# A sigmoid autoencoder on one core: y of the second half is written where x lay, and y is stored in whole rows

## The chip, the cores and the metric

The kernel runs on one core of one Trainium2 chip. The metric is the time of one execution on the device in microseconds (us). Of each kernel the median of several runs is given. One execution was recorded by the hardware profiler, and all rows below are of that one.

## The reference: what is computed

```python
VOCAB, DIM, BATCH = 10202, 32, 512
h = sigmoid(x @ w + b)        # x: 512 x 10202, w: 10202 x 32, b: 32
y = sigmoid(h @ w.T)          # y: 512 x 10202
```

All of it is float32. x and y take 20.9 MB each and w takes 1.3 MB. On the host, x is padded to 10240 columns and laid out so that each of the 128 partitions reads its share in one run of bytes.

## The kernel before

The batch is worked on in two halves of 256 rows (`HALVES`), and each half in two tiles of 128 rows (`BTILES`, index b). For each half three things happen.

First x of the half is loaded into `x_sb`, 80 KB on each partition, in two chunks of 40 of the 80 blocks (L85). One chunk is 5120 KB: 128 rows of 40,960 bytes. `x_sb` is a single buffer, so a chunk of the second half may be loaded only when TensorE has used the same chunk of the first half (the wait on `x_used`, L84). TensorE multiplies the blocks (L133, 80 for each half, each recorded as two), VectorE copies the partial sums (L165), and TensorE adds the four groups (L140). ScalarE takes the sigmoid and writes h (L175).

Then TensorE computes the logits in 20 steps (`HALF_PAIRS`) of 1024 columns in PSUM, with four PSUM buffers (L150). ScalarE takes the sigmoid of each step and writes it to y in SBUF (L184). Ten steps make one tile of 128 rows, five strips of 2048 columns.

Last the tile is stored by SyncE (L94). In the kernel before, a tile leaves in two pieces (`PIECES`): strips 0 to 2, 24,576 bytes a row, and strips 3 and 4, 16,232 bytes a row. There are four tiles, so there are eight stores. `y_sb` holds one half, 80 KB on each partition. Before ScalarE writes a piece of the second half it therefore waits until the same piece of the first half has been stored (`y_stored`, four semaphores, one for each tile and piece).

The order is fixed by hand. SyncE's queue holds w, then the four chunks of x, then the stores of y, and SyncE waits before each issue on its own semaphore: a chunk of x for `x_used`, a store for `logits_free`, which ScalarE counts up after each step. All transfers go through this one queue, in this order. TensorE's program is a loop over the two halves. ScalarE's is written out.

Of the kernel before, what the change touches and what calls it, by code (L numbers as in the profile page):

```python
# [7 lines left out]
GROUPS = 4  # L8
BATCH, VOCAB = 512, 10202
HALVES = 2  # L10
HB = BATCH // HALVES
BTILES = HB // P
BANK = 512
STRIP = GROUPS * BANK
STRIPS = -(-VOCAB // STRIP)
BLOCKS = STRIPS * (BANK // P)
TILES = BLOCKS * GROUPS
CHUNKS = 2
CHUNK = TILES // CHUNKS
PAIR = 2  # L20
PAIRS = GROUPS // PAIR
PAIR_BUFFERS = 4
HALF_PAIRS = BTILES * STRIPS * PAIRS
PIECES = [(0, 3), (3, 5)]
assert CHUNK % GROUPS == 0 and HALF_PAIRS % PAIR_BUFFERS == 0

F32 = mybir.dt.float32
ALU = mybir.AluOpType
ACT = mybir.ActivationFunctionType


def autoencoder(nc, x, wb, y):
    with ExitStack() as ctx:  # L33
        def sb(name, shape, dt=F32):
            return ctx.enter_context(nc.sbuf_tensor(name, shape, dt))
# [4 lines left out]
        def sem(name):  # L40
            return ctx.enter_context(nc.semaphore(name))

        x_sb = sb("x_sb", [P, TILES * HB])
        y_sb = sb("y_sb", [P, BTILES, STRIPS * STRIP])
        wb_sb = sb("wb_sb", [P, TILES * D + 1])
        wT_sb = sb("wT_sb", [P, BLOCKS * P])
        partial_sb = sb("partial_sb", [P, HB])
# [7 lines left out]
        logits_ps = psum("logits_ps", [P, PAIR_BUFFERS, PAIR, BANK])  # L55
# [4 lines left out]
        x_loaded = [sem(f"x_loaded{c}") for c in range(CHUNKS)]  # L60
# [7 lines left out]
        h_ready = sem("h_ready")  # L68
        logits_ready = sem("logits_ready")
        logits_free = sem("logits_free")  # L70
        y_stored = [[sem(f"y_stored{b}{s}") for s in range(len(PIECES))] for b in range(BTILES)]

        MASK_STEPS = 1 + GROUPS
        TURNS = [(0, 2), (2, 4), (4, 5)]
# [3 lines left out]
        @block.sync  # L78
        def _(sp):
            sp.dma_start(wb_sb[:, :], wb[:, :]).then_inc(w_loaded, 16)  # L80
            for half in range(HALVES):
                for c in range(CHUNKS):
                    if half > 0:
                        sp.wait_ge(x_used, (half - 1) * CHUNKS + c + 1)  # L84
                    sp.dma_start(x_sb[:, c * CHUNK * HB:(c + 1) * CHUNK * HB],  # L85
                                 x[half, :, c * CHUNK * HB:(c + 1) * CHUNK * HB]).then_inc(x_loaded[c], 16)
            for half in range(HALVES):
                for b in range(BTILES):
                    for s, (first, last) in enumerate(PIECES):
                        begin, end = first * STRIP, min(last * STRIP, VOCAB)  # L90

                        sp.wait_ge(logits_free, PAIR_BUFFERS + half * HALF_PAIRS
                                   + (b * STRIPS + last) * PAIRS)
                        sp.dma_start(y[half, b, :, begin:end],  # L94
                                     y_sb[:, b, begin:end]).then_inc(y_stored[b][s], 16)
            for b in range(BTILES):
                for s in range(len(PIECES)):
                    sp.wait_ge(y_stored[b][s], 16 * HALVES)

        @block.gpsimd  # L100
        def _(pool):
# [13 lines left out]
        def _(pe):  # L115
# [10 lines left out]
            with pe.Fori(0, HALVES) as half:  # L126

                pe.wait_ge(logits_free, half * HALF_PAIRS + 1)
                for c in range(CHUNKS):
                    pe.wait_ge(x_loaded[c], half * 16 + 16)  # L130
                    for t in range(c * CHUNK, (c + 1) * CHUNK):
                        g = t % GROUPS
                        step = nc.tensor.matmul(partial_ps[g * D:(g + 1) * D, :],  # L133
                                                wb_sb[:, t * D:(t + 1) * D],
                                                x_sb[:, t * HB:(t + 1) * HB],
                                                start=t < GROUPS, stop=t >= TILES - GROUPS)
                    step.then_inc(x_used, 1)
# [29 lines left out]
        @block.scalar  # L167
        def _(act):
            act.sem_inc(logits_free, PAIR_BUFFERS)
            act.wait_ge(masks_step, MASK_STEPS)  # L170
            nc.scalar.activation(warm[:, :], join[:, 0:1], ACT.Sigmoid)  # L171
            act.wait_ge(w_loaded, 16)
            for half in range(HALVES):
                act.wait_ge(total_ready, half + 1)  # L174
                nc.scalar.activation(h_sb[:, :], total_ps, ACT.Sigmoid,  # L175
                                     bias=wb_sb[:, TILES * D:TILES * D + 1]).then_inc(h_ready, 1)
                for b in range(BTILES):
                    for s, (first, last) in enumerate(PIECES):
                        if half > 0:
                            act.wait_ge(y_stored[b][s], 16 * half)  # L180
                        for m in range(first * PAIRS, last * PAIRS):
                            n = b * STRIPS * PAIRS + m
                            act.wait_ge(logits_ready, half * HALF_PAIRS + n + 1)
                            nc.scalar.activation(  # L184
                                y_sb[:, b, m * PAIR * BANK:(m + 1) * PAIR * BANK],
                                logits_ps[:, n % PAIR_BUFFERS, :, :],
                                ACT.Sigmoid).then_inc(logits_free, 1)


# [29 lines left out]
```

## Time and profile before

| | |
|---|---|
| median of 3 runs | 109.42 us (109.37 to 109.46) |
| the profiled execution | 108.98 us |
| its span, first to last instruction | 107.0 us |
| TensorE matmul busy | 61.7 us, 58% of the span |
| ScalarE busy | 39.3 us, 37% |
| VectorE busy | 3.9 us, 4% |
| packets of the one data queue | 95.7% of the time of the 16 DMA engines |
| bytes moved | 43.21 MB, 404 GB/s over the span |

The time of an execution contains about 2.0 us around the span (108.98 against 107.0). A digit of the DMA row of the page is the mean busy share of the 16 DMA engines in one fortieth of the span, 2.7 us. A DMA's "us to landing" runs from SyncE's issue to the last of its sixteen completions, so it holds the time in which the transfer stands behind others in the queue. A window counts a packet's whole size and time in the window in which it starts; windows of a few us can therefore show a share above 1.

### The profile page before, as it was taken

The page shows a single profiled execution, that of the slowest core. Times are in us where ns is not written, and L with a number is a line of the kernel's source. Part 1 is how long each engine was busy: PE and PEld are TensorE (multiplying, and loading weights), DVE is VectorE, ACT ScalarE, POOL GpSimd, SP SyncE. Part 2 cuts the span into 40 slices and gives each one's busy share as a digit, 9 for nine tenths or more (in the row PEclk, how much of TensorE's full clock was granted, in tenths as well). Part 3 has the DMA queues.
Part 4 walks back from the last instruction along what each step waited for, and adds up shares of the span by engine and source line. Part 5 has one row for each costly group of instructions (what it writes and reads, how often), then busy time and mean ns, then how long its engine had stood idle before and what let it go on. Part 6 is the DMA issues. An engine that isn't in the chain of part 4 may idle for free.

```text
span 107.0 us, 1172 instructions
## 1 busy us (share of the span) xinstructions
PE 61.7 (58%) x504; PEld 27.3 (25%) x504; DVE 3.9 (4%) x5; ACT 39.3 (37%) x44; POOL 2.1 (2%) x11
## 2 busy tenths in 40 slices
PE   0068001994009977999999999699999900000000
PEld 0067000451004433333333564333333200000000
DVE  0007300000000010000000000100000000000000
ACT  4000000000000004999999500199999990000000
POOL 5200000000000000000000000000000000000000
PEclk9999955569965699999999999999999995555555
DMA  3999989997999889999959999999999999999980
GB/s 80 402 498 490 429 352 444 490 490 337 389 490 490 368 383 475 460 398 398 460 227 420 432 411 407 465 441 401 434 442 438 423 396 437 422 441 419 410 340 30
DMA packets 1874, 43.21 MB, mean 404 GB/s; under 512 B 208, under 2 KB 208, under 8 KB 208
## 3 DMA queue, kind: packets, MB, share of 16 engines
q1 hardware_dynamic: 1872, 43.18, 95.7%
q8 instruction: 2, 0.03, 0.1%
HBM read 22.28 MB, written 20.89 MB: 404 GB/s over the span
## 4 chain that ended last, share of the span: by engine, by line
PE 32%; DMA 28%; ACT 17%; issue 2%; ACTq 1%; DVE 1%; SPq 1%
DMA x_sb<-x 28%; ACT y_sb L184 16%; PE logits_ps L150 16%; PE logits_ps L133 15%; PE logits_ps L140 1%; ACT h_sb L175 1%; ACTq L33 1%; DVE partial_sb L165 1%; SPq L85 0%; SPq L80 0%; ACTq L174 0%
## 5 line engine op out<-in xcount | busy, mean ns | idle before, releaser
L184 ACT ACTIVATE y_sb<-logits_ps 128x1024 f32<-128x1024 f32 x40 | 36.9, 1125 | 2.5 <-PE logits_ps L150 2.5
L150 PE MATMUL logits_ps<-wT_sb,h_sb 32*128 32x512 f32 x160 | 33.9, 634 | 1.6 <-ACT h_sb L175 1.2
L133 PE MATMUL logits_ps<-x_sb,wb_sb 128*32 128x256 f32 x320 | 22.6, 450 | 14.9 <-DMA x_sb<-x 14.9
L133 PEld LDWEIGHTS logits_ps<-x_sb,wb_sb 128*32 128x32 f32 x320 | 11.5, 129 | 26.0 <-DMA x_sb<-x 15.6
L150 PEld LDWEIGHTS logits_ps<-wT_sb,h_sb 32*128 32x128 f32 x160 | 11.5, 183 | 23.1 <-ACT y_sb L184 20.6
L175 ACT ACTIVATE h_sb<-logits_ps,wb_sb 128x256 f32<-128x256 f32 x2 | 0.9, 474 | 44.2 <-PE logits_ps L140 44.2
L121 PE MATMUL logits_ps<-ident,wb_sb 128*128 128x128 f32 x20 | 3.9, 380 | 6.4 <-DMA wb_sb<-wb 6.4
L121 PEld LDWEIGHTS logits_ps<-ident,wb_sb 128*128 128x128 f32 x20 | 3.7, 207 | 6.4 <-issue 6.4
L160 DVE COPY wT_sb<-logits_ps 128x1024 f32<-128x1024 f32 (+1 forms) x3 | 3.0, 1044 | 8.7 <-PE logits_ps L121 8.7
L165 DVE COPY partial_sb<-logits_ps 128x256 f32<-128x256 f32 x2 | 0.8, 424 | 54.6 <-PE logits_ps L133 54.6
L140 PE MATMUL logits_ps<-partial_sb,join 128*128 128x256 f32 x4 | 1.4, 431 | 1.1 <-DVE partial_sb L165 1.1
L171 ACT ACT_TABLE_LOAD x1 | 1.3, 1283 | 0.8 <-PEq L213 0.8
L110 POOL TENSOR_SCALAR_AFFINE_SELECT join<-join 128x128 f32<-128x128 f32 x4 | 1.2, 310 | 0.6
L140 PEld LDWEIGHTS logits_ps<-partial_sb,join 128*128 128x128 f32 x4 | 0.6, 188 | 2.1 <-DVE partial_sb L165 2.1
L171 ACT ACTIVATE warm<-join 128x1 f32<-128x1 f32 x1 | 0.2, 203 | 1.4 <-POOL join L110 1.4
L105 POOL TENSOR_SCALAR_AFFINE_SELECT ident<-ident 128x128 f32<-128x128 f32 x1 | 0.3, 294 | 0.2 <-POOL join L103 0.2
L102 POOL MEMSET ident<- 128x128 f32 x1 | 0.2, 206 | 0.3 <-POOLq L213 0.3
L103 POOL MEMSET join<- 128x128 f32 x1 | 0.2, 205 | 0.0
L213 POOL MEMSET const-float32-0.0<- 128x1 f32 x1 | 0.1, 99 | 0.2 <-issue 0.2
L213 POOL MEMSET const-bfloat16-1.0<- 128x1 bf16 x1 | 0.1, 102 | 0.0
L213 POOL MEMSET const-uint8-127<- 128x1 uint8 x1 | 0.1, 102 | 0.0
L213 POOL MEMSET const-float32-1.0<- 128x1 f32 x1 | 0.1, 99 | 0.0
## 6 DMA issues: line engine op xcount, KB each, us to landing
x_sb<-x SPq DMA_DIRECT2D x4, 5120.0 KB, 18.7
y<-y_sb SPq DMA_DIRECT2D x4, 3072.0 KB, 17.3
y<-y_sb SPq DMA_DIRECT2D x4, 2029.0 KB, 18.5
wb_sb<-wb SPq DMA_DIRECT2D x1, 1280.5 KB, 5.5
```

The lines of the kernel that those rows point to most:

```text
L33: with ExitStack() as ctx:
L110: pool.affine_select(out=join_v, in_=join_v, compare_op=ALU.not_equal, fill=1.0, base=-g * D, pattern=[[0, GROUPS], [-1, D]], channel_mult ...
L121: turn = nc.tensor.transpose(logits_ps[:, bank // PAIR, bank % PAIR, at:at + P], wb_sb[:, k * P:(k + 1) * P], ident[:, :])
L133: step = nc.tensor.matmul(partial_ps[g * D:(g + 1) * D, :], wb_sb[:, t * D:(t + 1) * D], x_sb[:, t * HB:(t + 1) * HB], start=t < GROUPS, s ...
L140: nc.tensor.matmul(total_ps, join[:, :], partial_sb[:, :], start=True, stop=True).then_inc(total_ready, 1)
L150: step = nc.tensor.matmul(logits_ps[:, n % PAIR_BUFFERS, i, :], h_sb[rows, b * P:(b + 1) * P], wT_sb[rows, j * BANK:(j + 1) * BANK], start ...
L160: nc.vector.tensor_copy(wT_sb[:, first * BANK:last * BANK].rearrange("p (i f) -> p i f", f=BANK), logits_ps[:, first // PAIR, 0:last - fir ...
L165: nc.vector.tensor_copy(partial_sb[:, :], partial_ps).then_inc(partial_copied, 1)
L171: nc.scalar.activation(warm[:, :], join[:, 0:1], ACT.Sigmoid)
L175: nc.scalar.activation(h_sb[:, :], total_ps, ACT.Sigmoid, bias=wb_sb[:, TILES * D:TILES * D + 1]).then_inc(h_ready, 1)
L184: nc.scalar.activation(y_sb[:, b, m * PAIR * BANK:(m + 1) * PAIR * BANK], logits_ps[:, n % PAIR_BUFFERS, :, :], ACT.Sigmoid).then_inc(logi ...
L213: nc = bacc.Bacc("TRN2", target_bir_lowering=False, num_devices=1)
```

## The change

`y_home` names where y of a half is written: `y_sb` for the first half, and the memory of `x_sb` for the second, where x has been used up by then (both are 20480 float32 on each partition). The waits of ScalarE on `y_stored` are gone, and one semaphore counts all stores. `PIECES` now says for each tile how it is stored: the two tiles of the first half and the last tile of the second in one store of whole rows of 40,808 bytes (5101 KB), the first tile of the second half in strips 0 and 1 (16,384 bytes a row) and strips 2 to 4 (24,424 bytes a row). So there are five stores. The chunks of x are cut by a list, `CUTS`, at the same places.

```diff
-CHUNKS = 2
-CHUNK = TILES // CHUNKS
+CUTS = [0, 40, TILES]
+CHUNKS = len(CUTS) - 1
-PIECES = [(0, 3), (3, 5)]
+PIECES = [[[(0, STRIPS)], [(0, STRIPS)]], [[(0, 2), (2, STRIPS)], [(0, STRIPS)]]]
 ...
         y_sb = sb("y_sb", [P, BTILES, STRIPS * STRIP])
+        y_home = [y_sb, x_sb[:, :].rearrange("p (b v) -> p b v", b=BTILES)]
 ...
-        y_stored = [[sem(f"y_stored{b}{s}") for s in range(len(PIECES))] for b in range(BTILES)]
+        y_stored = sem("y_stored")
 ...
-                    sp.dma_start(x_sb[:, c * CHUNK * HB:(c + 1) * CHUNK * HB],
-                                 x[half, :, c * CHUNK * HB:(c + 1) * CHUNK * HB]).then_inc(x_loaded[c], 16)
+                    begin, end = CUTS[c] * HB, CUTS[c + 1] * HB
+                    sp.dma_start(x_sb[:, begin:end], x[half, :, begin:end]).then_inc(x_loaded[c], 16)
+            stores = 0
             for half in range(HALVES):
                 for b in range(BTILES):
-                    for s, (first, last) in enumerate(PIECES):
+                    for first, last in PIECES[half][b]:
                         begin, end = first * STRIP, min(last * STRIP, VOCAB)
                         sp.wait_ge(logits_free, PAIR_BUFFERS + half * HALF_PAIRS
                                    + (b * STRIPS + last) * PAIRS)
                         sp.dma_start(y[half, b, :, begin:end],
-                                     y_sb[:, b, begin:end]).then_inc(y_stored[b][s], 16)
-            for b in range(BTILES):
-                for s in range(len(PIECES)):
-                    sp.wait_ge(y_stored[b][s], 16 * HALVES)
+                                     y_home[half][:, b, begin:end]).then_inc(y_stored, 16)
+                        stores += 1
+            sp.wait_ge(y_stored, 16 * stores)
 ...
-                for b in range(BTILES):
-                    for s, (first, last) in enumerate(PIECES):
-                        if half > 0:
-                            act.wait_ge(y_stored[b][s], 16 * half)
-                        for m in range(first * PAIRS, last * PAIRS):
-                            n = b * STRIPS * PAIRS + m
-                            act.wait_ge(logits_ready, half * HALF_PAIRS + n + 1)
-                            nc.scalar.activation(
-                                y_sb[:, b, m * PAIR * BANK:(m + 1) * PAIR * BANK],
-                                logits_ps[:, n % PAIR_BUFFERS, :, :],
-                                ACT.Sigmoid).then_inc(logits_free, 1)
+                for n in range(HALF_PAIRS):
+                    b, m = n // (STRIPS * PAIRS), n % (STRIPS * PAIRS)
+                    act.wait_ge(logits_ready, half * HALF_PAIRS + n + 1)
+                    nc.scalar.activation(
+                        y_home[half][:, b, m * PAIR * BANK:(m + 1) * PAIR * BANK],
+                        logits_ps[:, n % PAIR_BUFFERS, :, :],
+                        ACT.Sigmoid).then_inc(logits_free, 1)
```

This is SyncE's whole list of transfers before, from the first to the end of the program. `128x6144` is a store of strips 0 to 2 of one tile and `128x4058` one of strips 3 and 4. The two rows of L94 stand four times, once for each tile.

```order
-L80 DMA wb_sb<-wb 128x2561
-L85 DMA x_sb<-x 128x10240 x2
-L85 DMA x_sb<-x 128x10240 [waits x_used] x2
-L94 DMA y<-y_sb 128x6144 [waits logits_free]
-L94 DMA y<-y_sb 128x4058 [waits logits_free]
...
-L33 UNCONDITIONAL_BRANCH [waits y_stored10,y_stored11,y_stored01,y_stored00]
```

And this is the same list in the changed kernel.

```order
+L83 DMA wb_sb<-wb 128x2561
+L89 DMA x_sb<-x 128x10240 x2
+L89 DMA x_sb<-x 128x10240 [waits x_used] x2
+L98 DMA y<-y_sb 128x10202 [waits logits_free] x2
+L98 DMA y<-x_sb 128x4096 [waits logits_free]
+L98 DMA y<-x_sb 128x6106 [waits logits_free]
+L98 DMA y<-x_sb 128x10202 [waits logits_free]
+L34 UNCONDITIONAL_BRANCH [waits y_stored]
```

The loads stand as they did. Eight stores have become five, and those of the second half read the memory of `x_sb`.

On ScalarE, this is the second half before: h, and then the twenty steps that write y. The names `y_stored00` to `y_stored11` are the store of tile b and piece s.

```order
-L175 ACTIVATE h_sb<-logits_ps,wb_sb 128x256 [waits total_ready]
-L184 ACTIVATE y_sb<-logits_ps 128x1024 [waits logits_ready,y_stored00]
-L184 ACTIVATE y_sb<-logits_ps 128x1024 [waits logits_ready] x5
-L184 ACTIVATE y_sb<-logits_ps 128x1024 [waits logits_ready,y_stored01]
-L184 ACTIVATE y_sb<-logits_ps 128x1024 [waits logits_ready] x3
-L184 ACTIVATE y_sb<-logits_ps 128x1024 [waits logits_ready,y_stored10]
...
-L184 ACTIVATE y_sb<-logits_ps 128x1024 [waits logits_ready,y_stored11]
```

In the changed kernel ScalarE's program, from its first activation to its end, is this.

```order
+L174 ACTIVATE warm<-join 128x1 [waits masks_step]
+L178 ACTIVATE h_sb<-logits_ps,wb_sb 128x256 [waits total_ready,w_loaded]
+L183 ACTIVATE y_sb<-logits_ps 128x1024 [waits logits_ready] x20
+L178 ACTIVATE h_sb<-logits_ps,wb_sb 128x256 [waits total_ready]
+L183 ACTIVATE x_sb<-logits_ps 128x1024 [waits logits_ready] x20
+L34 UNCONDITIONAL_BRANCH
```

The four waits on stores are gone, and the twenty steps of the second half write to `x_sb`. TensorE, VectorE and GpSimd have the same instructions in the same order as before.

## Rows read from the trace of the kernel before

**Rows 1.** The page: span, bytes by slice, the data queue, HBM.

```profile
span 107.0 us, 1172 instructions
...
GB/s 80 402 498 490 429 352 444 490 490 337 389 490 490 368 383 475 460 398 398 460 227 420 432 411 407 465 441 401 434 442 438 423 396 437 422 441 419 410 340 30
...
q1 hardware_dynamic: 1872, 43.18, 95.7%
...
HBM read 22.28 MB, written 20.89 MB: 404 GB/s over the span
```

**Rows 2.** What SyncE's queue waited for: total us, times, longest us.

```profile
SPq L94 <- ACT y_sb L184: 46.4, 8, 14.6
SPq L85 <- PE logits_ps L133: 36.5, 2, 23.2
SPq L98 <- DMA y<-y_sb: 18.0, 2, 13.1
```

**Rows 3.** Windows: each engine's busy us (instructions), clock, DMA share, GB/s.

```profile
44.00:50.00 6.00, 6.00 (x30) 2.03 (x28) 0.00 (x0) 6.00 (x7) 0.00 (x0) 1.00 1.01 437
50.00:54.80 4.80, 4.80 (x24) 1.50 (x20) 0.00 (x0) 4.80 (x7) 0.00 (x0) 1.00 0.90 290
57.00:75.00 18.00, 16.66 (x201) 7.93 (x200) 0.42 (x1) 9.14 (x11) 0.00 (x0) 1.00 1.00 427
80.00:103.00 23.00, 5.67 (x26) 1.75 (x24) 0.00 (x0) 8.16 (x9) 0.00 (x0) 0.67 1.00 428
```

**Rows 4.** Loads of x: issues (duration ns, first and last start us), time to landing.

```profile
L85 SPq DMA_DIRECT2D x_sb<-x x2: 423/424/426, 1.2 to 1.6; - x2
...
DMA to landing us min/median/max: 17.2/23.8/30.3
...
L85 SPq DMA_DIRECT2D x_sb<-x x2: 328/328/328, 25.3 to 39.0; - x2
...
DMA to landing us min/median/max: 18.7/18.7/18.8
```

**Rows 5.** Stores of y of the first half, then of the second.

```profile
L94 SPq DMA_DIRECT2D y<-y_sb x4: 332/338/347, 47.6 to 60.4; - x4
...
DMA to landing us min/median/max: 17.4/19.6/21.7
...
L94 SPq DMA_DIRECT2D y<-y_sb x4: 332/332/332, 75.3 to 88.2; - x4
...
DMA to landing us min/median/max: 14.1/16.2/18.3
```

**Rows 6.** The sixth and seventh store alone.

```profile
L94 SPq DMA_DIRECT2D y<-y_sb x2: 332/332/332, 79.0 to 84.5; - x2
...
DMA to landing us min/median/max: 15.3/16.2/17.1
```

**Rows 7.** ScalarE in order of time: start, us, what.

```profile
41.95 18.44 ACT L184 ACTIVATE y_sb<-logits_ps 128x1024 f32<-128x1024 f32 x20 [1.23 <-PE logits_ps L150]
...
69.72 18.44 ACT L184 ACTIVATE y_sb<-logits_ps 128x1024 f32<-128x1024 f32 x20 [1.29 <-PE logits_ps L150]
```

**Rows 8.** The second store alone, issued at the end of the first tile.

```profile
L94 SPq DMA_DIRECT2D y<-y_sb x1: 344/344/344, 51.2 to 51.2; - x1
```

**Rows 9.** Windows at the first transfer and at the end, columns as in rows 3.

```profile
0.70:1.20 0.50, 0.00 (x0) 0.00 (x0) 0.00 (x0) 0.40 (x1) 0.35 (x2) 1.00 0.00 0
...
1.70:2.20 0.50, 0.00 (x0) 0.00 (x0) 0.00 (x0) 0.38 (x1) 0.32 (x1) 1.00 1.14 225
...
103.00:104.00 1.00, 0.00 (x0) 0.00 (x0) 0.00 (x0) 0.00 (x0) 0.00 (x0) 0.50 0.46 195
104.00:105.00 1.00, 0.00 (x0) 0.00 (x0) 0.00 (x0) 0.00 (x0) 0.00 (x0) 0.50 0.23 97
105.00:106.00 1.00, 0.00 (x0) 0.00 (x0) 0.00 (x0) 0.00 (x0) 0.00 (x0) 0.50 0.08 32
```

**Rows 10.** SyncE's first row in order of time.

```profile
0.74 0.38 SPq L80 DMA_DIRECT2D wb_sb<-wb  x1
```

More of the change, by code:

```diff
@@ L23 @@
 HALF_PAIRS = BTILES * STRIPS * PAIRS
-PIECES = [(0, 3), (3, 5)]
-assert CHUNK % GROUPS == 0 and HALF_PAIRS % PAIR_BUFFERS == 0
+PIECES = [[[(0, STRIPS)], [(0, STRIPS)]], [[(0, 2), (2, STRIPS)], [(0, STRIPS)]]]
+assert HALF_PAIRS % PAIR_BUFFERS == 0 and TILES * HB == BTILES * STRIPS * STRIP
 F32 = mybir.dt.float32
@@ L130, in _ @@
                     pe.wait_ge(x_loaded[c], half * 16 + 16)
-                    for t in range(c * CHUNK, (c + 1) * CHUNK):
+                    for t in range(CUTS[c], CUTS[c + 1]):
                         g = t % GROUPS
```

## The prediction

> **What bounds the kernel now.** I began with the page. The span is 107.0 us, the packets of the one data queue fill 95.7% of the 16 DMA engines' time, and the row of GB/s stays between about 340 and 500 from the third slice to the last but one, with one exception, a slice at 227 [rows 1]. TensorE is busy for 58% and ScalarE for 37%. So the kernel is bound by moving bytes, and a change can pay only by taking time out of the row of transfers, or by closing a hole in it.
>
> Next, the transfers one by one. Issue plus time to landing gives each landing. The chunks of x land at 31.9 (1.6 + 30.3), 44.1 and 57.7 us [rows 4]. The stores land at 65.0 for the first, 82.1 for the fourth, 89.4 for the fifth, 106.5 for the eighth [rows 5], and 94.3 and 101.6 for the sixth and seventh [rows 6]. Every one but the first loads stands behind another in the queue when it is issued: the fourth store is issued at 60.4, when the first has not even landed. From 57.7 on, the four tiles of y take 48.8 us, 12.2 us each: 57.7 to 82.1 is 24.4 us for the first two, 82.1 to 106.5 is 24.4 us for the last two.
>
> SyncE's own waits come third. It waited 46.4 us for ScalarE before stores and 36.5 us for TensorE before loads [rows 2]. These look large, but they cost nothing as long as the queue still has work at the moment of issue, and the even 12.2 us show that it had.
>
> Two things in the row of transfers are not plain copying. Between 50.0 and 54.8 us the rate drops to 290 GB/s from 437 [rows 3]. This is where the last load gives way to the first store; by that row it costs 4.8 x (1 - 290/437) = 1.6 us, and by the landings (57.7 - 44.1 = 13.6 us for the last chunk against 12.2 us for the one before it) 1.4 us. The other is the tail: the share of the DMA engines falls to 0.46, 0.23 and 0.08 in the last windows [rows 9]. So most of the 16 engines are done near 103.4 us, and a few that lag set the landing at 106.5.
>
> **The change part by part, against the profiled execution of 108.98 us (span 107.0).** That execution is 0.44 us below the median of 109.42; I take the same difference for both kernels.
>
> ScalarE's four waits on stores. The first guarded piece is needed at 69.7 us, when the second half's y begins [rows 7], and it was stored at 65.0. The last piece that is guarded landed at 82.1 and is written after 16 of the 20 steps, at 69.7 + 16 x 0.92 = 84.5. Twenty steps take 18.44 us in the first half, where no such wait stands, and 18.44 us in the second [rows 7]. Nothing waited, so removing the waits gives 0. The new home of y costs nothing on ScalarE either: same instruction, same size. Nor can it collide: x of the second half has been read by TensorE before h exists.
>
> The loads. Same sizes, same order, same waits: 0.
>
> The bytes. They are the same. What changes is the number of pieces that carry them. Each row of y is two packets before; in three of four tiles it is one in the changed kernel. That removes 3 x 128 packets, 24 from each of the 16 DMA engines, and three issues. No row of before has a 40.8 KB store, so I bound it. The nearest is a load of 40,960-byte rows: 5.243 MB in 12.1 us is 433 GB/s (the window of a load says 437 [rows 3]). The stores move 20.89 MB in 48.8 us, 428 GB/s (windows: 427 and 428). At 433 GB/s they would take 48.25 us, so the excess is 0.55 us for four tiles. If all of the excess comes from cutting rows in two, three of four tiles lose it: 3/4 x 0.55 = 0.41 us gained. If it comes from the direction and not from the cut, the gain is 0. Does the cut count at all? The seventh store moves 3.146 MB in 101.6 - 94.3 = 7.3 us, 431 GB/s; the eighth moves 2.078 MB in 4.9 us, 424 GB/s. The smaller piece is slower for each byte, as a fixed cost in each piece would make it, though the landings are read to a tenth only. I take a little over half of the upper end, 0.25 us. The tile that stays cut has pieces of other sizes but the same count: 0.
>
> A longer row could also be written to memory at another rate than a short one, better or worse. Above the two piece sizes the trace has only the loads, and they run faster, not slower; I allow 0.1 us each way.
>
> The issues. A store now waits for its whole tile, so I ask of each whether the queue still has work. The leading engines run dry about 3 us before a landing (103.4 against 106.5 [rows 9]). From issue to first packet an empty queue took 1.0 us at most: w is issued at 0.74 [rows 10] and packets run in the window from 1.7 [rows 9].
> The first store of the first half moves from 47.6 to 51.2 us, where its second piece was issued [rows 8]; its packets could start by 52.3, and the leading engines leave the last load at about 57.7 - 3 = 54.7, or 53.3 if the 1.4 us of the drop are not paid. Spare: 1.0 to 2.4 us.
> The second is issued at 60.4, where its second piece was issued before [rows 5]; the first tile's 12 us of packets cover it until 65 or later.
> The first piece of the third tile is ready after 4 steps instead of 6, at 73.5; the queue has work until 79. Its second piece is issued at 79.0 as before, with 4.9 us of the piece ahead of it still to run.
> The last store is now a whole tile, issued at 88.2 [rows 5]. The piece ahead of it lands near 94.3, the leading engines are free near 91.2, and its packets could start at 89.2. Spare: 2 us.
> So no issue is late, and holding back costs 0.
>
> The tail. The last store's last engines lag by what they lost earlier. Nothing in the change touches that: 0. The four waits at SyncE's end become one; they passed together with the last landing.
>
> The sum is 108.98 - 0.25 = 108.7 for a profiled execution, and 109.42 - 0.25 = 109.17 for the median. The Trainium skill has a rule that would give another result: in "SBUF — State Buffer", section "The DMA setup-cost knee", every transfer pays about 2 us that does not grow with its bytes, mostly until the last byte is confirmed. By it three transfers fewer would save 6 us, a median of 103.4, if they ran one after another. The trace speaks against that: the landings of queued stores lie 7.3 and 4.9 us apart, within 0.1 us of what their bytes need at 433 GB/s. The cost is paid beside the next transfer's packets, and only once at the end.
>
> **The rivals.**
>
> The stall goes. The 1.4 us around 50 to 55 us are lost where load and store meet. In the kernel before, the first store has been in the queue since 47.6, and the second is issued at 51.2, inside the stall. If it is the store standing ready that slows the last packets of x, a first store that comes at 51.2, and alone, slows fewer of them. For: the rate was 437 and only fell after 50, when both stores were there. Against: the same bytes have to turn from one direction to the other anyway, and a queue is worked off in order, whoever stands behind. If half of the stall goes, the median is 109.17 - 0.7 = 108.5.
>
> Nothing is gained. Packets of 16 and 24 KB are already long, and the 0.55 us of excess belong to writing y, not to the cut. Then the median is 109.4, at most 0.1 less. For: the trace rounds the landings, so that the difference of 431 and 424 GB/s is barely outside the rounding. Against: the load is faster by the same sort of amount.
>
> The queue runs dry (slower). The mechanism is an issue that comes too late for the leading engines, at the first store or at the last, because a store must wait for ten steps of ScalarE rather than six. It decides if a store must be issued more than 2.1 us (53.3 - 51.2) ahead of the time at which a leading engine wants it, at the first, or more than 3.0 us (91.2 - 88.2) at the last, as it would be if the engines fetch data well ahead of writing it. The price is the start of an empty queue, 1.0 us for each such place: 109.17 + 1.0 = 110.2 with one. For: before, every store was issued 3.8 us ahead or more (the fifth at 75.3, with the fourth landing at 82.1), so the trace does not show how little is enough. Against: the 1.0 us from issue to packet at the start. This is the case in which splitting pays, which is what the Trainium skill says in "Perfetto Trace Analysis", section "DMA Optimizations": smaller transfers may start sooner if the DMA engines are idle. Here they are not.
>
> **How the numbers follow.** What a measurement of this kernel can tell from no change is about 0.2%, 0.22 us, so "faster" begins at 109.20. The forecast, a gain of 0.25 us with its ends 0 and 0.5 (0.41 and the 0.1), has 0.52; of that I put 0.30 on faster and 0.22 on same, as the value stands just beyond the border. The stall goes: 0.13, all faster. Nothing is gained: 0.18, of which 0.15 same and 0.03 slower. The queue runs dry: 0.17, of which 0.15 slower and 0.02 same, where a part of a microsecond is lost. Together faster 0.43, same 0.39, slower 0.18. The time is the forecast's, 109.17. Its own range is 108.9 to 109.45. To hold 8 in 10 the range reaches to the half of the stall below, 108.5, and into the dry queue above, 109.8.
>
> **What would show it.** In the changed kernel's profile, whole tiles should land 12.1 us after the transfer ahead of them, not 12.2; the packets of the data queue should number 24 fewer on each engine and 48 fewer completions; ScalarE's two groups of twenty should again take 18.4 us; the last store should be issued at 88.2 and land near 106.2. The window 50 to 55 us should again be near 290 to 300 GB/s; if it is near 437, the first rival holds. A window of a few us below 400 GB/s that begins at 52 or at 91 us, and a last landing past 107, would show a dry queue. The prediction is wrong if tiles still take 12.2 us, or if the last landing moves by more than 0.5 us with the pace of the tiles unchanged.

## The result and the profile after

| | before | changed |
|---|---|---|
| first comparison, 9 runs each | 108.96 us (108.74 to 109.46) | 108.20 us (107.89 to 108.77) |
| second comparison, 35 and 12 runs | 109.02 us (108.53 to 109.42) | 107.97 us (107.55 to 108.88) |
| ratio, first comparison | | 0.9931, 95% interval 0.9911 to 0.9951 |
| ratio, second comparison | | 0.9923, 95% interval 0.9897 to 0.995 |
| the profiled execution, span | 108.98, 107.0 us | 108.54, 106.8 us |

The change makes the kernel 0.7 to 0.8% faster: the medians differ by 0.76 us in the first comparison and by 1.05 us in the second. Medians here and below are of fast runs; the only run that this leaves out is one of 109.34 us in e2. The forecast was 109.17 us, a gain of 0.25 us. A part of the distance to 108.20 is the base: with nine runs the kernel before has a median of 108.96, not 109.42. The rest is a gain three times as large as forecast.

The page of the changed kernel, beside [rows 1]:

```profile
span 106.8 us, 1163 instructions
...
GB/s 69 391 522 491 430 307 491 491 491 298 430 491 491 292 445 491 491 368 368 482 321 367 459 428 474 367 459 443 443 334 427 486 427 445 419 443 459 459 183 15
...
q1 hardware_dynamic: 1440, 43.18, 95.3%
```

There are 432 packets fewer in the data queue than the 1872 of before: 384 rows and 48 completions, as worked out. The bytes are the same.

Windows of the changed kernel, beside [rows 3], with the same columns:

```profile
44.00:50.00 6.00, 6.00 (x29) 2.05 (x28) 0.00 (x0) 6.00 (x7) 0.00 (x0) 1.00 1.01 437
50.00:54.80 4.80, 4.80 (x24) 1.50 (x20) 0.00 (x0) 4.80 (x7) 0.00 (x0) 1.00 0.99 336
57.00:75.00 18.00, 16.72 (x203) 8.09 (x202) 0.43 (x1) 9.20 (x11) 0.00 (x0) 1.00 1.00 431
80.00:103.00 23.00, 4.71 (x22) 1.41 (x20) 0.00 (x0) 7.20 (x8) 0.00 (x0) 0.64 1.00 431
```

Two things moved. The stores run at 431 GB/s instead of 427 and 428. And the hole between loads and stores is shallower, 336 GB/s instead of 290. A window of 4.8 us counts only three packets of x on each engine, by their starts, so this rate also depends on where they happen to start; the landings below are the firmer measure.

The last load and the three stores that carry the argument, beside [rows 4 to 6] (issue in us, then time to landing):

```profile
L89 SPq DMA_DIRECT2D x_sb<-x x1: 328/328/328, 38.1 to 38.1; - x1
DMA to landing us min/median/max: 19.8/19.8/19.8
...
L98 SPq DMA_DIRECT2D y<-y_sb x1: 348/348/348, 50.4 to 50.4; - x1
DMA to landing us min/median/max: 19.6/19.6/19.6
...
L98 SPq DMA_DIRECT2D y<-y_sb x1: 343/343/343, 59.5 to 59.5; - x1
DMA to landing us min/median/max: 22.6/22.6/22.6
...
L98 SPq DMA_DIRECT2D y<-x_sb x1: 332/332/332, 87.2 to 87.2; - x1
DMA to landing us min/median/max: 19.2/19.2/19.2
```

By the completions in the trace the loads end at 57.8, the first two tiles land at 70.0 and 82.1, the last at 106.4. From the end of the loads to the last landing that is 48.56 us, against 48.85 before. ScalarE, beside [rows 7], is as it was, 18.44 us for twenty steps:

```profile
41.06 18.44 ACT L183 ACTIVATE y_sb<-logits_ps 128x1024 f32<-128x1024 f32 x20 [1.23 <-PE logits_ps L153]
...
68.76 18.44 ACT L183 ACTIVATE x_sb<-logits_ps 128x1024 f32<-128x1024 f32 x20 [1.23 <-PE logits_ps L153]
```

This one execution lands its last store only 0.1 us earlier than the one of before. It is a late one: its span of 106.8 us stands in a list of 106.1 to 107.0. Its ScalarE began at 41.06 us, nearly a microsecond earlier than before, so its first store was issued at 50.4 and not at 51.2. Its last load landed at 57.8, no earlier than before. The experiments ask whether the early issue cost it that.

### The profile page after: what moved, and what is told of

Its sections match the earlier page's. It is cut to its first block, busy times and chain, and to the rows that moved or that the text cites. A ratio compares the mean times of both kernels' runs of the same rounds, so it can differ in the third digit from the quotient of the medians.

```text
span 106.8 us, 1163 instructions
## 1 busy us (share of the span) xinstructions
PE 60.6 (57%) x504; PEld 27.1 (25%) x504; DVE 3.9 (4%) x5; ACT 39.3 (37%) x44; POOL 2.1 (2%) x11
## 4 chain that ended last, share of the span: by engine, by line
PE 31%; DMA 28%; ACT 18%; ACTq 1%; DVE 1%; SPq 1%; issue 1%
DMA x_sb<-x 28%; ACT x_sb L183 16%; PE logits_ps L153 16%; PE logits_ps L136 14%; PE logits_ps L143 1%; ACT y_sb L183 1%; ACT h_sb L178 1%; ACTq L34 1%; DVE partial_sb L168 1%; SPq L89 0%; SPq L83 0%; ACTq L177 0%
## 5 line engine op out<-in xcount | busy, mean ns | idle before, releaser
L136 PE MATMUL logits_ps<-x_sb,wb_sb 128*32 128x256 f32 x320 | 20.9, 425 | 15.2 <-DMA x_sb<-x 15.2
L183 ACT ACTIVATE y_sb<-logits_ps 128x1024 f32<-128x1024 f32 x20 | 18.4, 1124 | 1.2 <-PE logits_ps L153 1.2
L183 ACT ACTIVATE x_sb<-logits_ps 128x1024 f32<-128x1024 f32 x20 | 18.4, 1124 | 1.2 <-PE logits_ps L153 1.2
L136 PEld LDWEIGHTS logits_ps<-x_sb,wb_sb 128*32 128x32 f32 x320 | 10.8, 122 | 25.4 <-DMA x_sb<-x 16.1
L124 PE MATMUL logits_ps<-ident,wb_sb 128*128 128x128 f32 x20 | 4.5, 422 | 6.3 <-DMA wb_sb<-wb 6.3
```

The costliest lines, as they stand in the source:

```text
L124: turn = nc.tensor.transpose(logits_ps[:, bank // PAIR, bank % PAIR, at:at + P], wb_sb[:, k * P:(k + 1) * P], ident[:, :])
L136: step = nc.tensor.matmul(partial_ps[g * D:(g + 1) * D, :], wb_sb[:, t * D:(t + 1) * D], x_sb[:, t * HB:(t + 1) * HB], start=t < GROUPS, s ...
L183: nc.scalar.activation(y_home[half][:, b, m * PAIR * BANK:(m + 1) * PAIR * BANK], logits_ps[:, n % PAIR_BUFFERS, :, :], ACT.Sigmoid).then_ ...
```

## The experiments

The runs came in four groups, each with its own runs of the kernel before: 109.02 us for e1 to e4, 109.04 for e5 to e8 (on the same chip), 108.99 for e9 to e12, and 108.97 for e13 to e16 (two other chips). A ratio is always to before in the same group. Where runs of two groups are compared, the text says so. "The time around the span" is the time of an execution less its span.

**e1, eight stores in the new home.** The changed kernel with the pieces of the kernel before.

```diff
-PIECES = [[[(0, STRIPS)], [(0, STRIPS)]], [[(0, 2), (2, STRIPS)], [(0, STRIPS)]]]
+PIECES = [[[(0, 3), (3, STRIPS)], [(0, 3), (3, STRIPS)]], [[(0, 3), (3, STRIPS)], [(0, 3), (3, STRIPS)]]]
```

> The changed kernel with the eight stores of before (strips 0 to 2, strips 3 and 4 of every tile); only the home of y in the second half and ScalarE's missing waits differ from before. Theory A (whole rows carry the gain: fewer packets, and the stall between the last load and the first store is shorter when the first store comes late): the time of before, ratio 1.000 within 0.002. Theory B (the new home or the missing waits carry it): ratio 0.993, as the changed kernel. The rate between 50 and 54.8 us stays near 290 GB/s under A.

Measured: 108.68 us, ratio 0.9961 (0.9942 to 0.9979). Neither theory: not 1.000 and not 0.993. Of the 0.34 us, 0.17 lie around the span: that time is 1.79 us on average here and 1.96 before. Inside, the last load lands as late as before, at 57.8 us.

**e2, the first store held.** As e1, but the first piece waits for the fifth strip.

```diff
+                        ready = STRIPS if half == 0 and b == 0 else last
                         sp.wait_ge(logits_free, PAIR_BUFFERS + half * HALF_PAIRS
-                                   + (b * STRIPS + last) * PAIRS)
+                                   + (b * STRIPS + ready) * PAIRS)
```

> As the one above, with eight stores, but the very first store is held until the fifth strip is written, so both pieces of the first tile are issued together near 51 us. Theory S (the stall: a store that stands ready while the last load runs slows it): about 0.5 us faster than the kernel above, ratio 0.995 to before, rate between 50 and 54.8 us near 330 GB/s. Theory P (the gain is all from the number of packets): no gain, ratio 1.000. Theory D (the queue runs dry): slower, 1.005.

Measured: 108.35 us, 0.9944 (0.9917 to 0.9972). That is 0.33 us less than e1 with not a packet fewer; the intervals of the two overlap, so alone it settles nothing.

**e3, one tile whole.** As e1, the first tile in one store.

```diff
+PIECES = [[[(0, STRIPS)], [(0, 3), (3, STRIPS)]], [[(0, 3), (3, STRIPS)], [(0, 3), (3, STRIPS)]]]
```

> Seven stores: the first tile in one store of whole rows, the other three in two pieces each, y of the second half in the memory of x. Theory S: most of the changed kernel's gain is here already, ratio 0.994 to 0.996. Theory P: a third of the packets' gain of 0.25 us, ratio 0.999.

Measured: 108.31 us, 0.9946 (0.9923 to 0.9969), 0.7 us below before by the medians and within the range of theory S.

**e4, the changed kernel again.**

> The changed kernel again, on the chip of the three above, so that they are compared with it there. Expected 0.993 as measured before, 0.75 us, under every theory; if it is 0.997 here, a part of the first comparison was the chip or the run.

Measured: 107.97 us, 0.9923 (0.9897 to 0.995). Its profiled execution had the first store at 51.7:

```profile
L89 SPq DMA_DIRECT2D x_sb<-x x1: 328/328/328, 39.4 to 39.4; - x1
DMA to landing us min/median/max: 17.7/17.7/17.7
...
L98 SPq DMA_DIRECT2D y<-y_sb x1: 348/348/348, 51.7 to 51.7; - x1
DMA to landing us min/median/max: 17.5/17.5/17.5
...
50.00:54.80 4.80, 4.80 (x24) 1.68 (x24) 0.00 (x0) 4.80 (x6) 0.00 (x0) 1.00 1.05 430
```

The load lands at 57.1 and the window shows 430 GB/s. The same kernel, the same work: with the issue 1.3 us later the load ends 0.8 us earlier, and the kernel too (span 106.0). The rows of TensorE's granted clock by slice (2.7 us each) differ where the first chunks of x are used, first the changed kernel's, then e4's:

```profile
PEclk9999975599755999999999999999999965555555
...
PEclk9999965559985589999999999999999997555555
```

The clock was at its lower level, half of full speed, for slices 7 and 8 in the one and for slices 7 to 9 in the other, after TensorE had stood idle for want of x.

**e5, the first store earlier.** The changed kernel with the first tile cut after strip 0.

```diff
+PIECES = [[[(0, 1), (1, STRIPS)], [(0, STRIPS)]], [[(0, 2), (2, STRIPS)], [(0, STRIPS)]]]
```

> The changed kernel, but the first tile leaves as strip 0 alone (8 KB rows, ready near 44 us) and strips 1 to 4 (ready near 51 us, as the whole tile was). Theory S (a store that stands ready while the last load runs lengthens the stall): the leading engines' stall comes back, most of 0.4 us is lost against the changed kernel, ratio 0.996 to before. Theory P (packets): 8 more packets an engine, 0.08 us lost, ratio 0.993.

Measured: 108.62 us, 0.9963 (0.9944 to 0.9982). Theory S: the interval leaves out the 0.993 of theory P. Against e8, which is the changed kernel with unused semaphores in the same group, it is 0.3 us slower, but those two intervals overlap. The window of the hole is the deepest of all:

```profile
50.00:54.80 4.80, 4.80 (x24) 1.60 (x22) 0.00 (x0) 4.80 (x6) 0.00 (x0) 1.00 0.88 276
```

The first store is issued at 43.4 us here, and from then to 50.8 us no packet of x takes over 1.6 us. In the kernel before, with the issue at 47.6, the slow packets begin at 50.8 us too. Waiting behind the load costs nothing by itself; what it lengthens are the last packets of x.

**e6, the first store two steps later.** The changed kernel, with one line more at the wait.

```diff
+                        later = 2 if half == 0 and b == 0 else 0
                         sp.wait_ge(logits_free, PAIR_BUFFERS + half * HALF_PAIRS
-                                   + (b * STRIPS + last) * PAIRS)
+                                   + (b * STRIPS + last) * PAIRS + later)
```

> The changed kernel, but the first store is held for two more steps of ScalarE, to about 53 us. Theory S: the stall between load and store shrinks further, up to 0.5 us faster than the changed kernel, unless the queue runs dry. Theory D (the queue runs dry when the issue is less than about 2 us ahead): up to 1 us slower than the changed kernel, with a hole in the DMA share near 54 us. If both are near their border, the same.

Measured: 107.25 us, 0.9829 (0.9805 to 0.9852). It is 1.8 us faster than before and 1.1 us faster than e8 of the same group. Against the changed kernel in e4, of another group, it is 0.7 us faster, and the intervals lie apart.

```profile
L89 SPq DMA_DIRECT2D x_sb<-x x1: 328/328/328, 38.1 to 38.1; - x1
DMA to landing us min/median/max: 18.7/18.7/18.7
...
L99 SPq DMA_DIRECT2D y<-y_sb x1: 348/348/348, 52.2 to 52.2; - x1
DMA to landing us min/median/max: 16.8/16.8/16.8
```

The last load was issued at the same moment as in the changed kernel's trace, 38.1 us, and lands 1.0 us earlier, at 56.8.

**e7, the third tile whole.**

```diff
+PIECES = [[[(0, STRIPS)], [(0, STRIPS)]], [[(0, STRIPS)], [(0, STRIPS)]]]
```

> The changed kernel with the third tile too in one store of whole rows. It is then issued near 79 us, when the leading engines have just finished the second tile. Theory D: the leading engines stand idle for the start of a store, about 1 us, and since their work sets the pace the end moves by up to 1 us, less 0.1 us for the packets saved: 0.5 to 0.9 us slower than the changed kernel. If only the engines that lag set the end, they are 2.5 us behind and never run dry: 0.1 us faster.

Measured: 107.73 us, 0.9881 (0.9859 to 0.9903). The leading engines do run dry when the third store is issued at 78.9 us: 12 of the 16 stand idle for 1.0 to 1.5 us, until packets start at 79.7. It costs nothing, for this tile and the next still land 12.1 us after the one ahead, at 93.5 and 105.5:

```profile
78.00:82.00 4.00, 4.00 (x20) 1.50 (x20) 0.00 (x0) 4.00 (x5) 0.00 (x0) 1.00 0.81 347
103.00:104.00 1.00, 0.00 (x0) 0.00 (x0) 0.00 (x0) 0.00 (x0) 0.00 (x0) 0.50 0.10 41
```

**e8, twelve more semaphores.**

```diff
+        spare = [sem(f"spare{k}") for k in range(12)]
```

> The changed kernel with twelve more semaphores that nothing uses. The time of an execution is about 2.0 us longer than its span in the kernel before and 1.8 us in the changed one and in the kernels above, which have three semaphores fewer. Theory C (the time around the span grows with the number of semaphores): 0.06 us each, so 0.8 us longer around the span and as much in all, ratio 1.000. Rival (it is the final waits, the code or its length): the time around the span stays 1.8 us, ratio 0.993.

Measured: 108.33 us, 0.9937 (0.9915 to 0.9958), and 1.77 us around the span. The number of semaphores is not what makes that time 2.0 us before.

**e9, before with its first store held, and nothing else.**

```diff
-                        sp.wait_ge(logits_free, PAIR_BUFFERS + half * HALF_PAIRS
-                                   + (b * STRIPS + last) * PAIRS)
+                        ready = 12 if half == 0 and b == 0 else (b * STRIPS + last) * PAIRS
+                        sp.wait_ge(logits_free, PAIR_BUFFERS + half * HALF_PAIRS + ready)
```

> The kernel before in everything, but its first store is held until 12 steps of ScalarE are done, about 53 us instead of 47.6; both pieces of the first tile are then issued together. Theory S (a store that stands ready while the last load runs lengthens the stall): 0.9 to 1.3 us faster than before, ratio 0.988 to 0.992, the last load landing near 56.8 instead of 57.7. Theory P (the gain is from packets and bookkeeping): ratio 1.000.

Measured: 107.76 us, 0.9877 (0.9854 to 0.9899). This is the cleanest of the runs: eight stores, the old home, all waits, and 1.2 us gained by issuing the first tile's two stores later, the first by 5 us (52.7 instead of 47.6) and the second by 2 us (53.1 instead of 51.2). It does not tell apart what each of the two holds gives.

```profile
L85 SPq DMA_DIRECT2D x_sb<-x x1: 328/328/328, 38.6 to 38.6; - x1
DMA to landing us min/median/max: 18.3/18.3/18.3
...
L94 SPq DMA_DIRECT2D y<-y_sb x2: 348/390/431, 52.7 to 53.1; - x2
...
L94 SPq DMA_DIRECT2D y<-y_sb x1: 333/333/333, 87.8 to 87.8; - x1
DMA to landing us min/median/max: 17.9/17.9/17.9
```

By the completions the load lands at 56.8 instead of 57.7, the last store at 105.7 instead of 106.5.

**e10, the stores without the new home.** `y_home = [y_sb, y_sb]`; the two stores of the first half count on a semaphore each (`y_first`), and ScalarE waits on it before it writes the same tile of the second half.

```diff
+                    if half > 0 and m == 0:
+                        act.wait_ge(y_first[b], 16)
```

> The changed kernel's five stores, but y of the second half stays in y_sb, and ScalarE waits for the whole tile of the first half before it writes over it. From the landings 70 and 82 us against the steps that need them at 69.7 and 78.9 us, ScalarE would lose 3 us and issue the last store near 91.5 instead of 88.2. Theory D (the leading engines run dry, and that costs the end): up to 1 us slower than the changed kernel. Theory L (the engines that lag by 2.5 us set the end, the others may wait): the same as the changed kernel, 0.993 of before, since the lagging engines would want the last store only at about 93.5 us.

Measured: 108.26 us, 0.9919 (0.9891 to 0.9947), the ratio of the changed kernel in its own two comparisons (0.9931 and 0.9923). ScalarE did lose what was worked out:

```profile
70.08 9.27 ACT L187 ACTIVATE y_sb<-logits_ps 128x1024 f32<-128x1024 f32 x10 [2.62 <-DMA y<-y_sb]
82.19 9.27 ACT L187 ACTIVATE y_sb<-logits_ps 128x1024 f32<-128x1024 f32 x10 [2.84 <-DMA y<-y_sb]
...
L99 SPq DMA_DIRECT2D y<-y_sb x1: 332/332/332, 91.5 to 91.5; - x1
DMA to landing us min/median/max: 15.0/15.0/15.0
```

The last store was issued at 91.5 and landed at 106.5. The leading engines idled 0.7 to 1.7 us before it, and the end did not move. So the new home, which makes whole rows possible without ScalarE waiting, brought no time by that.

**e11, all tiles whole and the first store three steps later.** e7's `PIECES` and e6's line with 3.

> The changed kernel with the third tile whole too (0.3 us faster by its run alone) and the first store held for three more steps, to about 54 us. By theory S and L the two gains add up: about 107.0 us, ratio 0.982, with the last load landing near 56 us. If the first store now comes too late for the engines that lag, it is slower than the kernel with two steps, above 107.3.

Measured: 107.14 us, 0.9845 (0.9806 to 0.9883), the lowest median of all, but not told apart from e6. The load now lands at the pace of the one before it, at 56.3, and almost no packet starts after 103:

```profile
L89 SPq DMA_DIRECT2D x_sb<-x x1: 328/328/328, 38.8 to 38.8; - x1
DMA to landing us min/median/max: 17.5/17.5/17.5
...
L99 SPq DMA_DIRECT2D y<-y_sb x1: 348/348/348, 53.8 to 53.8; - x1
DMA to landing us min/median/max: 14.8/14.8/14.8
...
103.00:104.00 1.00, 0.00 (x0) 0.00 (x0) 0.00 (x0) 0.00 (x0) 0.00 (x0) 0.50 0.01 0
```

**e12, before with one final wait.**

```diff
-            for b in range(BTILES):
-                for s in range(len(PIECES)):
-                    sp.wait_ge(y_stored[b][s], 16 * HALVES)
+            sp.wait_ge(y_last, 16 * BTILES * len(PIECES))
```

> The kernel before with one change: the stores of the second half count on one semaphore of their own, and SyncE waits once at the end instead of four times. The first comparison left 0.2 us outside the span (2.0 against 1.8) unexplained, and more semaphores have not changed it. If it is the waits at the end, the time around the span is 1.8 us here and the kernel is 0.2 to 0.3 us faster than before. If it is ScalarE's waits or the home of y, it stays 2.0.

Measured: 109.05 us, 0.9995 (0.9976 to 1.0013), and 1.99 us around the span. So the final waits are not what makes it 2.0 us.

**e13 and e14, the new home with and without ScalarE's waits.** Both are the kernel before with `y_home`; e14 lacks these lines:

```diff
-                        if half > 0:
-                            act.wait_ge(y_stored[b][s], 16 * half)
```

> The kernel before with one change: y of the second half is written to the memory of x; ScalarE's waits, the four semaphores, the eight stores and the final waits stay. If the home is what shortens the time around the span, it is 1.8 us here; if not, 2.0 us. Inside the span nothing waits on it: the span of before, 107.0 us, ratio 0.998 to 1.000.

> As the one above, without ScalarE's four waits; the four semaphores of the stores and SyncE's four final waits stay. If the waits on ScalarE are what makes the time around the span longer, it is 1.8 us here and 2.0 above. If it stays 2.0 in both, it is the four semaphores that the stores count on.

Measured: e13 108.89 us, 1.001 (0.9988 to 1.0033), with 1.99 us around the span (1.91 to 2.08). e14 108.96 us, 0.9997 (0.9971 to 1.0023), with 1.80 (1.75 to 1.83). So the four waits on ScalarE make the time around the span 0.2 us longer, though ScalarE loses nothing by them inside it. But e14 as a whole is not faster: the median of its spans is 107.2 against 107.0. e1, which differs from e14 only in how the stores are counted, has 106.9, in another group. The ten spans of e14 run from 106.6 to 107.6, so the difference may be scatter.

**e15, TensorE's loop written out.** `for half in range(HALVES):` instead of `pe.Fori`.

> The changed kernel with TensorE's loop over the halves written out, so that its program is about twice as long and more than two pieces of 16 KB of it are fetched while the kernel runs. Theory L (the engine that lost 1.5 us to such a fetch near 27 us lands last in every transfer after it and sets the end): each further fetch costs one engine 1.5 us; the end moves only if it falls on an engine that lags already: 0 to 3 us slower than the changed kernel. Rival (the fetches do not matter): no change.

Measured: 107.97 us, 0.9927 (0.9902 to 0.9952), the ratio of the changed kernel. Its page has four packets of program where the others have two:

```profile
q8 instruction: 4, 0.07, 0.2%
```

Twice the fetches cost nothing that shows. In the trace the four packets start at 26.8, 49.6, 64.0 and 81.0 us and take about 1 us each. It fits "no change" and the lower end of theory L, so by its time it tells nothing apart.

**e16, the first store five steps later.** As e11 with 5.

> All tiles whole, the first store held for five more steps of ScalarE, to about 56 us, two steps later than the fastest kernel so far. The leading engines finish the last load at 54.3 us and even the last one at 56.3, so both run dry: the leading ones by about 2.5 us, the last by about 1 us. Expected: slower than with three steps by 1 to 2 us, 108.1 to 109.1. If it is as fast, the issue time does not limit there.

Measured: 108.31 us, 0.9966 (0.9919 to 1.0013). That is 1.2 us slower than e11 of another group. Now all engines run dry, most of them for 1.6 to 2.1 us, the one that finishes the load last for 0.2 us:

```profile
L89 SPq DMA_DIRECT2D x_sb<-x x1: 328/328/328, 38.2 to 38.2; - x1
DMA to landing us min/median/max: 18.0/18.0/18.0
...
L99 SPq DMA_DIRECT2D y<-y_sb x1: 348/348/348, 55.1 to 55.1; - x1
DMA to landing us min/median/max: 14.2/14.2/14.2
...
50.00:54.80 4.80, 4.80 (x24) 1.50 (x20) 0.00 (x0) 4.80 (x7) 0.00 (x0) 1.00 0.67 285
```

The low window here is another thing than before: its DMA share is 0.67, an idle queue, where the hole of before had 0.90, packets that took longer. The idle time is not all of the loss. On the engine that ends last in this trace six packets of y between 59 and 69 us took 1.55 to 1.68 us instead of 1.51, and smaller delays follow; at 57.5 us it was level with the engine that ends last in e11, and it ends 1.2 us after it. Why those packets were slow is not shown.

The sixteen completions of each transfer and all packets stand in the traces. This table takes from them the first completion (of the leading engine) and the last, in us, how long the last load took after the one before it, and the stretch: the time by which packets of x that start after 49 us exceed their usual 1.51 us, summed and shared out over the 16 engines. The last column is the median in us, from four groups of runs and, for the changed kernel, from the first comparison. Each row but for the median is one execution.

```
        first store  last load lands  after the load before  stretch  end of the   median
        issued       first / last     first / last                    last store
e5      43.4         55.2 / 57.7      13.0 / 13.8            1.15     106.4        108.62
e12     47.0         55.3 / 58.0      13.3 / 14.0            1.36     106.9        109.05
e1      47.2         55.1 / 57.8      12.9 / 13.7            1.10     106.6        108.68
e13     47.5         55.0 / 57.9      12.9 / 13.9            1.08     106.6        108.89
e14     47.5         55.0 / 57.4      12.8 / 13.5            0.99     106.3        108.96
before  47.6         55.2 / 57.7      13.2 / 13.5            1.12     106.5        109.0
e10     50.3         54.8 / 57.9      12.7 / 14.0            1.10     106.5        108.26
changed 50.4         54.7 / 57.8      12.6 / 13.8            0.99     106.4        108.20
e15     50.6         54.6 / 57.3      12.5 / 13.4            0.79     105.8        107.97
e8      50.6         54.9 / 57.7      12.7 / 13.8            0.98     106.3        108.33
e3      50.7         54.6 / 57.4      12.3 / 13.6            0.61     106.1        108.31
e7      51.2         54.5 / 57.1      12.4 / 13.2            0.48     105.5        107.73
e2      51.3         54.6 / 57.6      12.5 / 13.7            0.50     106.2        108.35
e4      51.7         54.5 / 57.1      12.4 / 13.1            0.27     105.6        107.97
e6      52.2         54.2 / 56.8      12.1 / 12.8            0.09     105.4        107.25
e9      52.7         54.2 / 56.8      12.1 / 12.7            0.08     105.7        107.76
e11     53.8         54.3 / 56.3      12.1 / 12.1            0.00     104.9        107.14
e16     55.1         54.4 / 56.3      12.1 / 12.2            0.00     106.1        108.31
```

The stretch is 0.8 to 1.4 us for every issue up to 50.6 us, falls from there, and is gone at 53.8.

## Why the prediction was wrong

**The step that failed** is the one on the issues, "So no issue is late, and holding back costs 0". That no issue is late was right. That its time is worth 0 was wrong in sign: in this kernel a store that stands in the queue while the last packets of a load run makes them slower. From about 50.6 us on a later issue is better, down to the moment when the engines want it; between 43.4 and 50.6 us the moment makes no clear difference. The hole of 1.4 us that I priced as unchanged depends on the first store's issue: the last load takes 13.5 us with an issue at 47.6 and 12.1 with one at 53.8, which is what a load takes anyway. The edit that whole rows forced, to wait for ten steps instead of six, was counted only as a risk. I had it as the rival "The stall goes", with a chance of 0.13, and had named the argument against it: that bytes must turn from one direction to the other whoever stands behind. In e11 they turn without any loss, and in e9 with 0.08 us of stretch.

**The packets** were right. From the last load's landing to the last store's it took 48.85 us with eight stores (before, e1, and e9), 48.75 with one tile whole (e3), 48.56 and 48.55 with three (the changed kernel and e4), 48.47 with four (e7): 0.1 us for each tile that is not cut. Forecast were 0.25 for three; it is 0.29. The packets say the same: a whole row takes 1.509 us, its two pieces 0.912 and 0.609, which is 12 ns more, and an engine has eight rows of a tile. A row of x, 40,960 bytes, takes 1.514 us, so storing whole rows is as fast as loading, and the rival "Nothing is gained" is ruled out. e2 has 48.59 with eight stores: its first store lands 7.1 us after the load instead of 7.4, and from there to the end it takes 41.45 us against 41.48 before. The rule of the Trainium skill in "SBUF — State Buffer", "The DMA setup-cost knee", a fixed cost of about 2 us for every transfer, does not show in this queue of waiting stores: three transfers fewer were worth 0.29 us and not 6.

**ScalarE's waits** were priced at 0 because nothing waits on them. Inside the span that is right (18.44 us in both). Around it they are worth about 0.17 us (1.80 us in e14 against 1.97 before), which no row of the span can show. That this helps the whole was not shown in e14.

**The sum as measured.** 0.29 for the packets and 0.17 around the span leave 0.30 us of the first comparison's 0.76, and 0.59 of the 1.05 of the second, for the stall. That share is a remainder of medians, not a measurement: the changed kernel's own first trace shows none of it (the last load took 13.8 us, before 13.5), e4's shows 0.5 us. What the stall takes goes with the moment of issue, and issues of 50.4 to 51.7 were seen for one and the same kernel. This would also explain why the changed kernel scatters over 1.3 us where before scattered over 0.9, but e15, with an issue at 50.6, ends as early as 105.8, so the issue is not all of it.

**The dry queue** did not happen, and its price was wrong too. I counted spare time to the leading engines. But one engine is 1.2 to 1.6 us behind the next slowest from the second load on (it completes at 31.7 to 32.0 us in every trace, the other fifteen by 30.7 at most), and in the trace of the changed kernel it is the one that ends last. The packets, followed on each engine from the end of one to the start of the next, show what delayed it: in every trace one 16 KB packet of program (queue q8) takes 1.0 us of one engine, at 25.5 us in the changed kernel's trace and near 27 us in the others, and that engine's next packet of x takes 2.0 us instead of 1.51, together 1.5 us. In e7 and e10 most engines stood idle, for 1.0 to 1.5 and for 0.7 to 1.7 us, and the end did not move; in e16, where the last one idles as well, it did, though not by idle time alone. The Trainium skill, "Perfetto Trace Analysis", section "DMA Optimizations", says that splitting may let some transfers start sooner and that this may help if the engines are generally idle. They were not, and e5 shows a price of splitting so that a store is issued early: 108.62 us, against 108.33 in e8 of the same group and 107.97 in e4 of another.

**What stays open.** Why a waiting store slows a load. The traces show packets of x, which take 1.51 us each, stretched to as much as 3.0 us near the end of the last load in the kernel before: 28 of them between 50.8 and 53.2 us, the last one or two of every engine. With the first store at 52.7 us (e9) there are two, at 53.8 us (e11) none. That would fit an engine that begins to fetch the next transfer's data while it still writes, but no run here separates that from other causes. Open too is why waits that do not wait cost time around the span, and whether the first or the second of the two held stores brought e9's gain.

## What to carry to other kernels

A queue that never runs empty is not enough: look at the rate where one direction of transfer gives way to the other, and if it dips while the DMA share stays near 1, try issuing the first transfer of the new direction as late as it can be without the slowest engine running dry. Here a later issue was worth more (0.7 us for two more steps in e6 against e4, 1.2 us in e9) than all the whole rows together, 0.29 us. Five more steps instead of three lost 1.2 us again, so the moment has to be tried. Measure slack against the engine that lands last, not against the first that is free. Merging two queued stores of 2 to 3 MB into one brought a tenth of a microsecond here.

## What the runs showed that I had not expected

The fastest version, e11, keeps the change and holds back the first store: 107.14 us against 108.99. e9 gets two thirds of that, 107.76 us, from the kernel before by changing one wait. And a faster TensorE may make this kernel slower. In the changed kernel's trace the granted clock rose a slice sooner in the first load than in e4's, the first store was issued at 50.4 us instead of 51.7, and the kernel ended 0.8 us later. These are two executions, and e15's goes half against it (issue at 50.6, end 0.2 us after e4's), so it is not shown.
